# Experts: weights stationary in the up product, inner dimension split 112 + 64, with column and row tiles

**Profile.** How to read it: one execution, slowest core, us unless ns; L and a number is a source line. 1 busy time by engine, 2 the same in 40 slices (tenths; PEclk the granted TensorE clock), 3 DMA queues, 4 the chain that set the end, 5 groups by cost and what they waited for, 6 DMA issues and landing times.

```text
span 981.8 us, 13994 instructions
## 1 busy us (share of the span) xinstructions
PE 806.1 (82%) x4057; PEld 474.0 (48%) x4064; DVE 505.1 (51%) x1308; ACT 455.0 (46%) x915; POOL 405.0 (41%) x494
## 2 busy tenths in 40 slices
PE   6865679767799999955696999988975879999991
PEld 4531235545477777742232333232323647777771
DVE  5895897542133323315495888877754123333321
ACT  3256785321134444462464777765762114444440
POOL 0253000077436666661311222211265706666663
PEclk9975999778999999986797999999997989999996
DMA  8937779123567777759846222201032457778766
GB/s 256 294 131 178 193 185 382 47 102 134 160 160 149 149 150 149 149 87 97 153 109 193 44 45 45 44 24 23 1 110 85 142 165 146 150 146 151 150 112 160
DMA packets 107194, 131.30 MB, mean 134 GB/s; under 512 B 19144, under 2 KB 96904, under 8 KB 106120
## 3 DMA queue, kind: packets, MB, share of 16 engines
q1 hardware_dynamic: 84104, 99.69, 37.8%
q0 software_dynamic: 23040, 31.00, 19.3%
HBM read 74.23 MB, written 56.21 MB: 133 GB/s over the span
## 4 chain that ended last, share of the span: by engine, by line
PE 54%; DMA 12%; issue 11%; DVE 11%; ACT 7%; POOL 4%; SPq 2%; POOLq 0%; ACTq 0%; DVEq 0%
PE PS L770 9%; PE PS L795 6%; PE PS L883 6%; PE PS L867 6%; PE PS L941 5%; PE PS L717 4%; DMA y1b<-stack_mem,meta_i 4%; DMA y0b<-stack_mem,meta_i 3%; PE PS L736 3%; PE PS L453 2%; PE PS L758 2%; DMA parts<-W 2%; PE PS L542 2%; PE PS L782 2%; POOL y1a L1894 1%
## 5 line engine op out<-in xcount | busy, mean ns | idle before, releaser
L1356 DVE TENSOR_REDUCE nm<-PS 128x1 f32<-128x512 f32 x256 | 162.1, 683 | 47.5 <-PE PS L867 47.0
L770 PE MATMUL PS<-W,stack_mem 128*128 (+1 forms) x512 | 176.5, 469 | 3.5 <-DVE stack_mem L1307 3.5
L1792 ACT ACTIVATE e_mem<-PS 128x512 f32<-128x512 f32 x256 | 139.4, 599 | 65.9 <-PE PS L941 65.2
L1324 DVE TENSOR_TENSOR e_mem<-e_mem,PS 128x176 f32<-128x176 f32 x128 | 43.2, 338 | 218.6 <-ACT e_mem L1692 189.0
L1878 POOL DMA_INDIRECT xbuf<-W,idx x96 | 94.8, 988 | 91.2 <-issue 83.1
L795 PE MATMUL PS<-stack_mem,e_mem 88*128 88x256 f32 x512 | 121.3, 379 | 2.1 <-ACT e_mem L1672 2.1
L867 PE MATMUL PS<-stack_mem 96*128 96x512 bf16 x256 | 99.4, 396 | 15.9 <-DMA stack_mem<-parts 8.7
L770 PEld LDWEIGHTS PS<-W,stack_mem 128*128 128x128 f32 x512 | 94.0, 194 | 37.1 <-DVE stack_mem L1307 4.7
L1682 ACT ACTIVATE stack_mem<-PS,meta_w 128x256 f32<-128x256 f32 x128 | 53.8, 471 | 117.5 <-PE PS L795 117.5
L941 PE MATMUL PS<-stack_mem 99*128 99x512 bf16 x256 | 97.8, 388 | 10.7 <-DMA stack_mem<-mr 7.8
L795 PEld LDWEIGHTS PS<-stack_mem,e_mem 88*128 88x128 f32 x512 | 92.2, 190 | 13.1 <-ACT e_mem L1672 2.6
(11 more groups left out here) (208 smaller groups left out, 1284.5 us busy)
## 6 DMA issues: line engine op xcount, KB each, us to landing
stack_mem<-xbuf SPq DMA_DIRECT2D x64, 289.0 KB, 3.6
stack_mem<-w_dram SPq DMA_DIRECT2D x64, 176.0 KB
xbuf<-empty SPq DMA_DIRECT2D x2, 4624.0 KB, 27.7
parts<-W SPq DMA_DIRECT2D x64, 128.0 KB
W<-w_dram SPq DMA_DIRECT2D x2, 3584.0 KB, 13.8
W<-w_dram SPq DMA_DIRECT2D x2, 3136.0 KB, 24.1
stack_mem<-parts SPq DMA_DIRECT2D x32, 192.0 KB
stack_mem<-parts SPq DMA_DIRECT2D x64, 96.0 KB
```

The source lines that it names most:

```text
L770: last = mm(PS[:, 2 + 2 * (k % 2) + s, 0:2 * INTER], XBT[k % 2][:, c, s * P:(s + 1) * P], W13[:, bass.ds(e * (C * 2 * INTER) + c * 2 * INT ...
L1324: v.tensor_tensor(GE[k % 2][s], HE[k % 2][s], PS[:, 2 + 2 * (k % 2) + s, INTER:2 * INTER], ALU.mult)\
L1356: v.tensor_reduce(nm[:, w % 2, x // MU, x % MU:x % MU + 1], PS[:, row_bank(z), :], AX_X, ALU.max, negate=True).then_inc(S["u1_maxed"], 1)
L1792: act_fn(E[j % 2][:, m, :], PS[:, y % 3, :], ACT.Exp, scale=SCALE1).then_inc(S["u1_exp"], 1)
```

**Starting point.**

| what | value |
|---|---|
| median of 3 runs | 981.07 us (978.56 to 981.43) |
| the profiled execution's own time | 983.58 us |
| its span in the profile | 981.8 us |
| mean granted TensorE clock | 0.908 of full speed |
| busy over the span: PE, PEld, DVE, ACT, POOL | 82%, 48%, 51%, 46%, 41% |
| busy from 340 to 380 us (first expert stage): PE, PEld, DVE, ACT, POOL | 40.00, 30.53, 12.28, 16.75, 26.40 us of 40 |
| granted clock and DMA share in that stretch | 1.00, 0.76 |
| the two expert stages, from the first to the last up product | 268 to 430 us, 798 to 956 us |
| records of L770 (the up product) | 512, for 256 products in the program: a float32 product is two passes |

**Reference program.**

```python
DIM, INTER, N_EXPERTS, TOP_K, CAPACITY = 256, 176, 32, 6, 256
xb = xbuf[:E * CAP].reshape(E, CAP, D)                     # 32 x 256 x 256
h  = silu(einsum('ecd,edi->eci', xb, w1)) * einsum('ecd,edi->eci', xb, w3)
ob = einsum('eci,eid->ecd', h, w2).reshape(E * CAP, D)
y  = zeros((T, D)).at[t_s].add(ob[buf_idx] * w_s[:, None])
```

**Patch.** The up product now has the weights stationary and the 256 turned rows moving, so its result comes out with the inner dimension on the partitions, and no transposes of it are needed. The inner dimension is split into 112 and 64. The first weight tile takes 128 columns, of which rows 0 to 111 of the result are used. The last 64 are done for the two halves of the token rows in two column tiles of 64 (`up_last`), and their part of the down product in two row tiles of 64, for which the 64 rows of w2 are loaded twice. The output of the two halves goes to banks 6 and 7. VectorE copies the turned rows ahead of the gate's product, and TensorE's loop is unrolled.

```diff
+IC = 64
+IA = INTER - IC
...
-        GT = [take(e_mem, 512)[0:IH, :].rearrange("p (i s) -> p i s", i=2) for _ in range(2)]
-        HE = [[take(e_mem, INTER) for _ in range(2)] for _ in range(2)]
-        GE = [[take(e_mem, INTER) for _ in range(2)] for _ in range(2)]
+        HEA = [take(e_mem, CAP) for _ in range(2)]
+        HEC = [take(e_mem, P) for _ in range(2)]
+        GEA = [take(e_mem, CAP) for _ in range(2)]
+        GEC = [take(e_mem, P) for _ in range(2)]
...   # SyncE
-                    sp.dma_start(W2E[k], d["w2"][bass.ds(e * IH, IH), :].rearrange("p (i n) -> p i n", i=2))\
-                        .then_inc(S[f"e_w2{k}"], 16)
+                    sp.dma_start(W2E[k][0:IH, 0, :], d["w2"][bass.ds(e * IH, IH), 0:D]).then_inc(S[f"e_w2{k}"], 16)
+                    sp.dma_start(W2E[k][IH:IA, 0, :], d["w2"][bass.ds(e * IH, IA - IH), D:]).then_inc(S[f"e_w2{k}"], 16)
+                    for s in range(2):
+                        sp.dma_start(W2E[k][s * IC:(s + 1) * IC, 1, :], d["w2"][bass.ds(e * IH + (IA - IH), IC), D:])\
+                            .then_inc(S[f"e_w2{k}"], 16)
...   # TensorE
-                def up(e, k, s, fresh):
...
-                def turn_g(e, k, fresh):
...
+                def up_last(e, k, fresh):
+                    pe.wait_ge(S["e_xbt"], NE * n + e + 1)
...
+                    for x in range(2):
+                        for c in range(C):
+                            for t in range(2):
+                                mm(PS[t * IC:(t + 1) * IC, 2 + 2 * (k % 2) + x, CAP:CAP + P],
+                                   weights(e, c, x * INTER + IA, IC), XBT[k % 2][:, c, t * P:(t + 1) * P],
+                                   start=(c == 0), stop=(c == C - 1), skip_group_check=True)
+                def up(e, k):
+                    for x in range(2):
+                        for c in range(C):
+                            last = mm(PS[:, 2 + 2 * (k % 2) + x, 0:CAP], weights(e, c, x * INTER, P), XBT[k % 2][:, c, :],
+                                      start=(c == 0), stop=(c == C - 1), skip_group_check=True)
+                        last.then_inc(S["e_h"], 1)
+                def down(e, k, h, fresh):
...
                     for s in range(2):
-                        for i in range(2):
-                            last = mm(PS[:, 7, s * D:(s + 1) * D], GT[k % 2][:, i, s * P:(s + 1) * P], W2E[k][:, i, :],
-                                      start=(i == 0), stop=(i == 1))
+                        mm(PS[:, 6 + s, 0:D], GEA[k % 2][0:IA, s * P:(s + 1) * P], W2E[k][0:IA, 0, :], start=True, stop=False)
+                    for s in range(2):
+                        rows = slice(s * IC, (s + 1) * IC)
+                        last = mm(PS[:, 6 + s, 0:D], GEC[k % 2][rows, :], W2E[k][rows, 1, :], start=False, stop=True)
                     last.then_inc(S["e_out"], 1)
                 def step(e, k, h, first=False, last=False):
-                    up(e, k, 0, first and k < 2)
-                    if not (first and k == 0):
-                        turn_g(e - 1, before, first and k == 1)
-                    up(e, k, 1, first and k < 2)
+                    up(e, k)
                     if not (last and k == NB - 1):
                         turn_x(e + 1, after, h + (k + 1) // NB, first and k == 0)
                     if not (first and k == 0):
                         down(e - 1, before, h if k else h - 1, first and k == 1)
+                    if not (last and k == NB - 1):
+                        up_last(e + 1, after, first and k == 0)
...
-                with pe.Fori(1, NE // NB - 1) as h:
+                for h in range(1, NE // NB - 1):
...   # VectorE
-                    for s in range(2):
-                        dve.wait_ge(S["e_silu"], 2 * (NE * n + e) + s + 1)
...
-                        v.tensor_tensor(GE[k % 2][s], HE[k % 2][s], PS[:, 2 + 2 * (k % 2) + s, INTER:2 * INTER], ALU.mult)\
-                            .then_inc(S["e_g"], 1)
                     if not (last and k == NB - 1):
                         turned(e + 1, k + 1, first and k == 0)
+                    for x, (dst, src, cols) in enumerate(((GEA, HEA, slice(0, CAP)), (GEC, HEC, slice(CAP, CAP + P)))):
+                        dve.wait_ge(S["e_silu"], 2 * (NE * n + e) + x + 1)
+                        dve.wait_ge(S["e_h"], 2 * (NE * n + e) + 2)
+                        v.tensor_tensor(dst[k % 2], src[k % 2], PS[:, 3 + 2 * (k % 2), cols], ALU.mult).then_inc(S["e_g"], 1)
...   # ScalarE
-                def turned_g(e, k, fresh):
...
-                    for s in range(2):
-                        act.wait_ge(S["e_h"], 2 * (NE * n + e) + s + 1)
...
-                        act_fn(HE[k % 2][s], PS[:, 2 + 2 * (k % 2) + s, 0:INTER], ACT.Silu).then_inc(S["e_silu"], 1)
+                    for dst, cols in ((HEA, slice(0, CAP)), (HEC, slice(CAP, CAP + P))):
+                        act_fn(dst[k % 2], PS[:, 2 + 2 * (k % 2), cols], ACT.Silu).then_inc(S["e_silu"], 1)
+                    if not (first and k == 0):
+                        weigh(e - 1, before, h if k else h - 1, first or (fresh_h and k == 0))
```

More of the change, by code:

```diff
@@ L189, in macaron_kernel @@
         XB = [take(stack_mem, 2 * ROW).rearrange("p (s r) -> p s r", s=2) for _ in range(NB)]
-        W2E = [take(stack_mem, 512)[0:IH, :].rearrange("p (i n) -> p i n", i=2) for _ in range(NB)]
+        W2E = [take(stack_mem, 512).rearrange("p (i n) -> p i n", i=2) for _ in range(NB)]
         XBT = [take(stack_mem, 512).rearrange("p (c s) -> p c s", c=C) for _ in range(2)]
@@ L254, in macaron_kernel @@
         e_xb0 e_xb1 e_xb2 e_xb3 e_w20 e_w21 e_w22 e_w23 e_meta e_xbt_psum e_xbt
-        e_h e_silu e_g e_gt_psum e_gt e_out e_ob pool_turn y_added0 y_added1 y_sum""".split()
+        e_h e_silu e_g e_out e_ob pool_turn y_added0 y_added1 y_sum""".split()
         S = {n: sem(n) for n in names}
@@ L760, in turn_x @@
                     last.then_inc(S["e_xbt_psum"], 1)
-                def up(e, k, s, fresh):
-                    if s == 0:
-                        pe.wait_ge(S["e_xbt"], NE * n + e + 1)
-                    if not fresh:
[L768 to L773, removed]
@@ L775, in turn_g @@
-                def turn_g(e, k, fresh):
-                    pe.wait_ge(S["e_g"], 2 * (NE * n + e) + 2)
-                    if not fresh:
-                        pe.wait_ge(S["e_gt"], NE * n + e)
-                    for i in range(2):
-                        for s in range(2):
-                            last = nc.tensor.transpose(PS[0:IH, 6, (2 * i + s) * P:(2 * i + s + 1) * P],
-                                                       GE[k % 2][s][:, i * IH:(i + 1) * IH], ident[:, :])
-                    last.then_inc(S["e_gt_psum"], 1)
@@ L786, in down, with weights @@
-                def down(e, k, h, fresh):
-                    pe.wait_ge(S["e_gt"], NE * n + e + 1)
-                    pe.wait_ge(S[f"e_w2{k}"], 16 * (NE // NB) * n + 16 * (h + 1))
+                def weights(e, c, lo, width):
+                    at_e = e * (C * SI) + c * SI + lo
+                    return W13[:, at_e:at_e + width]
+                def up_last(e, k, fresh):
+                    pe.wait_ge(S["e_xbt"], NE * n + e + 1)
+                    if e == NE - NB:
+                        pe.wait_ge(S["w13_tail"], 16 * (n + 1))
+                    if not fresh:
+                        pe.wait_ge(S["e_g"], 2 * (NE * n + e) - 2)
+                    for x in range(2):
[4 more added lines that the diff above has]
+                                   start=(c == 0), stop=(c == C - 1), skip_group_check=True)
@@ new lines, in up @@
+                def up(e, k):
[5 more added lines that the diff above has]
+                def down(e, k, h, fresh):
+                    pe.wait_ge(S["e_g"], 2 * (NE * n + e) + 2)
+                    pe.wait_ge(S[f"e_w2{k}"], 64 * (NE // NB) * n + 64 * (h + 1))
@@ L812, in experts @@
                 turn_x(0, 0, 0, True)
+                up_last(0, 0, True)
                 for k in range(NB):
                     step(k, k, 0, first=True)
-                with pe.Fori(1, NE // NB - 1) as h:
+                for h in range(1, NE // NB - 1):
                     for k in range(NB):
                         step(NB * h + k, k, h)
-                pe.wait_ge(S["w13_tail"], 16 * (n + 1))
                 for k in range(NB):
                     step(NE - NB + k, k, NE // NB - 1, last=True)
-                turn_g(NE - 1, NB - 1, False)
                 down(NE - 1, NB - 1, NE // NB - 1, False)
@@ L1318, in step @@
                     v.tensor_copy(meta_i[:, k, :], XB[k][:, :, D]).then_inc(S["e_meta"], 1)
-                    for s in range(2):
-                        dve.wait_ge(S["e_silu"], 2 * (NE * n + e) + s + 1)
-                        if not (first and k < 2):
-                            dve.wait_ge(S["e_gt_psum"], NE * n + e - 1)
-                        v.tensor_tensor(GE[k % 2][s], HE[k % 2][s], PS[:, 2 + 2 * (k % 2) + s, INTER:2 * INTER], ALU.mult)\
```

(22 more changed lines are left out.)

**After the run.** New time over old: 0.9929, so faster.

The change took the kernel from 981.25 us (8 runs, 978.56 to 983.32) to 973.79 us (8 runs, 971.24 to 976.01). The ratio is 0.9929 with a 95% interval of 0.9914 to 0.9944: 7.5 us faster, where 17 us were forecast.

A forecast was written before the change was run, and what follows sets the result against it. TensorE was taken to bound both expert stages: 0.44 + 1.73 + 0.87 + 1.30 + 0.36 = 4.70 us per expert instead of 4.98, 0.27 us less, 64 times, saving 17 us. Predicted 964 us, range 946 to 986 us.

The forecast's parts named there:

- TensorE bounds the stages: Both expert stages: TensorE's pieces follow one another without a gap, 4.98 us per expert, 64 times in the kernel.
- The terms by columns: Per expert on TensorE: 0.44 + 1.73 + 0.87 + 1.30 us, sized from passes of 256 columns at 0.216 us.
- The transposes of x: Start of an expert's TensorE work: kept by the change, 0.44 us; only the gated rows' transposes go.
- the full down products: Down product, first 112 inner columns: two full products, 0.87 us per expert.
- the full up product: Up product, first 112 inner columns: four products of 256 columns, 1.73 us as L795 took before.
- column tiles run side by side: Up product, last 64 inner columns: eight products of 128 columns overlap, 0.87 us instead of 1.73 us.
- row tiles do: Down product, last 64 inner columns: two row tiles assumed to overlap, 0.43 us instead of 0.87 us.
- The strongest way to the other side: Expert tiles run in series: step 5.63 us, kernel about 1023 us; slower overall was given 0.17.
- the size of the change of shape: Between TensorE pieces of different tile shape: 0.12 us each, three per expert, 0.36 us per step.
- The costs off the path: Beside TensorE: GpSimd's own cycle about 4.2 us, below the step; 64 KB more DMA per expert, within slack.

**Why the prediction was right in direction and too high in size.**

The main cause of the outcome: TensorE, which works without a gap in both expert stages, has 0.64 us less of columns to stream per expert (4.34 instead of 4.98 us), but changes its tile shape three times per expert, and each change costs 0.18 us on average. That takes 0.54 us back, and the step falls from 4.98 to 4.88 us only. Five changes per expert, with the same products in another order, made it 5.23 us and the kernel 23 us slower than with the change (ratio 1.0163 to before); one and a half, with two experts taken together, made it 4.61 us and the kernel 961.64 us beside 985.69 us (ratio 0.9772).

- That TensorE bounds the stages held: its pieces follow each other without a gap before and after.
- The terms by columns held. The transposes of x (0.44 us), the full down products (0.87 us), and the full up product (1.73 us where it follows a full product) came out as they were sized from the rows of before.
- That column tiles run side by side held: sixteen passes take 1.02 us, and 1.98 us when the same number is done in the full shape, which made the kernel 1023.08 us. That row tiles do was taken over from column tiles without a row of its own; it held too, with four passes of 256 columns in 0.63 us, where one after the other they would need 0.87 us.
- The strongest way to the other side, tiles in series since a product's second pass waits for its first, did not happen: the passes of two neighbouring column tiles start 0.007 us apart.
- The step that failed is the size of the change of shape. The prediction took eight column-tile passes in an attention layer, 1.07 us long, subtracted two passes of 0.43 us, and made of the remaining 0.2 us an estimate of 0.12 us for each change. The traces after show 0.20, 0.15 and 0.19 us. Three times 0.06 us is 0.18 us per step, which is 11.5 of the forecast 17 us.
- The figure of 0.12 us was read wrongly, fits its own layer by luck, and does not carry over. A record ends with the tail of its last product: the full down products have a record of 1.03 us and take 0.87 us in the chain. So 0.16 of the 0.2 us is such a tail and no change of shape. The starts tell the price (kernel before, second attention):
```profile
602.83 0.60 ACT L1792 ACTIVATE e_mem<-PS 128x512 f32<-128x512 f32 x1 [0.32 <-PE PS L941]
603.22 0.38 PE L941 MATMUL PS<-stack_mem 99*128 99x512 bf16 x1
603.44 0.38 PE L867 MATMUL PS<-stack_mem 96*128 96x512 bf16 x1
604.75 0.39 PE L941 MATMUL PS<-stack_mem 99*128 99x512 bf16 x1
```
  From the last pass ahead of the column tiles to the first behind them it is 604.75 - 603.44 = 1.31 us, for passes worth 0.22 + 2 x 0.43 = 1.08 us. That is 0.23 us for two changes of shape, into the tiles and out of them, 0.12 us each. ScalarE is no part of it: the last exponentials that the tiles can have waited for were done at 603.43 us, 0.32 us before the tiles start at 603.75 us.
- Why a change costs more in the experts is not shown. The traces point at the weight loads: behind a change the first load starts with its product and not ahead of it. That first load takes 0.18, 0.13 and 0.19 us at the three changes in the experts, which cost 0.20, 0.15 and 0.19 us, and 0.11 and 0.10 us at the two in the attention layer, which cost 0.12 us on average. No run changed the length of a load alone.
- What was not in the sum: the ends of the stages became 1.77 us shorter in all, because the last gated rows need no transposes and no copy, and the starts became 2.69 us longer, because the first column tiles come on top at a granted clock of 0.65. Together they lose about 0.9 us. With 5.66 us from the steps, the stages account for 4.74 of the 8.1 us between the two profiled spans. The other 3.4 us lie where the kernel wasn't changed, and their cause is open.
- The costs off the path stayed off it. GpSimd still idles for ScalarE at each expert (0.57 to 0.95 us at most of them), and the DMA share rose from 0.76 to 0.84 without a wait of TensorE.

The Trainium skill, "TensorEngine Tiling (Array Packing)", section Key Properties, says that changing the tiling mode, not just the tile, drains the engine. This case's traces agree: from one column tile to the other there is no such cost, from one shape to another it is 0.15 to 0.20 us in the experts.

**What to carry to other kernels.**

Count the changes of tile shape beside the columns: here each costs as much as about 210 columns of one pass (0.18 us at 0.216 us for 256). Put work of one shape together before splitting it finer; taking two experts together halved the changes and brought another 1.6% of the kernel's time. A price that was read in one place need not hold in another: the attention layer paid 0.12 us for a change, the experts 0.18 us. And read a piece from the end of the piece before it to its own end, or from start to start around it, since the length of its record leaves out what lies ahead of its first product and takes in the tail of its last.

**What the runs showed of the hardware.**

A matmul that opens a sum in one half of a PSUM bank ends a sum that is still open in the other half. In the run with two experts together, the second expert's full down products opened theirs while the first's were open in the same banks, and the row tiles that followed replaced the first expert's sums instead of adding to them: leaving the first 112 inner columns of every even expert out of the reference moves its output by 0.20372 of its norm, and that run's output was off by the same 0.20372. With no opening flag on the second expert's products both sums were kept, at the same time (ratios 0.9767 and 0.9772). The Trainium skill, "PSUM — Partial Sum Buffer", section The four PSUM rules, says that the first matmul of a group clears the marks of the whole 2 KiB bank it writes in, not only of its own columns; both runs agree.
